# A ragged neighbour list made one stream through DRAM, and a table split subtracted on TensorE

### Which function is being tuned?

```python
src = concatenate([s, d, loop]); dst = concatenate([d, s, loop])   # then sorted by dst
feat = concatenate([x[dst], x[src] - x[dst]], axis=-1)
msg = feat @ W.T + b                                  # W: 128 x 256
out = segment_max(msg, dst, num_segments=6250)
x = layernorm(x + where(isfinite(out), out, 0.0))
```

### What was edited?

The ragged lists of the 125 partitions are written to a DRAM buffer, one row of `STRIDE` = 304 words each; their lengths are exchanged through DRAM; and each of the 128 partitions computes at which place of the concatenated stream its own chunk of 112 columns begins (92 new ones and 20 that overlap the chunk before). Three gathers of 112 words fetch the pieces of up to three rows that make up a chunk, and VectorE adds them. `LIST` falls from 168 to 112, so there are 14 list blocks for 21. The table's split into three bf16 parts moves: before, ScalarE cast and VectorE subtracted in SBUF; now TensorE subtracts each part in PSUM by a matmul with minus the identity, and ScalarE copies all three parts out of PSUM. The fills of the parts' last partitions move from VectorE to GpSimd. The core of the diff:

```diff
-    LIST = 21 * SLOTS
+    LIST = 14 * SLOTS
+    OVERLAP = REST
+    STEP = LIST - OVERLAP
+    LEAST = LIST // 2
+    LONGEST = 192
+    STRIDE = LONGEST + LIST
+    LOOKS = 3
+    assert STRIDE % 16 == 0 and OVERLAP >= REST - 1
...
     RING = 4
     STATIC_1, STATIC_2 = 31, 36
+    WINDOW_AT = 26
...
+            sp.wait_ge(s_zeros, 1)
+            zero_cols = zeros.bitcast(I32)[:, 0:STRIDE // 16]
+            for at, n in ((0, 1), ((HI + 1) * STRIDE, P + LOOKS - HI - 1)):
+                sp.dma_start(rests[at:at + n * STRIDE].rearrange("(a k) -> a k", a=16 * n), zero_cols[0:16 * n, :]
+                             ).then_inc(s_rest_zero, 16)
...
+            sp.wait_ge(s_rest_n, 2)
+            sp.dma_start(rest_counts.rearrange("(p a) -> p a", a=1), rest_all[:, :]).then_inc(s_counts, 16)
+            sp.wait_ge(s_counts, 16)
+            sp.dma_start(counts, bass.AP(tensor=rest_counts.tensor, offset=0, ap=[[0, P], [1, P]])
+                         ).then_inc(s_counts_back, 16)
+            sp.wait_ge(s_rest_list, 1)
+            sp.dma_start(rests[STRIDE:(HI + 1) * STRIDE].rearrange("(p k) -> p k", k=STRIDE), rest_bit[0:HI, 0:STRIDE]
+                         ).then_inc(s_rests, 16)
...
+            lowest_of = parts_sb[:, :, :, :].rearrange("p n l d -> p n (l d)").bitcast(F32)
+            pool.wait_ge(s_const, CONSTS)
+            for n in range(3):
+                if n:
+                    pool.wait_ge(s_lowest_parts, n)
+                pool.memset(lowest_of[96:P, n, :], LOWEST_PAIRS[n]).then_inc(s_lowest_parts, 1)
...
-            for k in range(BLOCK_LIST):
+            for k in range(WINDOW_AT):
+                gather_static(k)
+            pool.wait_ge(s_rest_zero, 32)
+            pool.wait_ge(s_rests, 16)
+            pool.wait_ge(s_look, 1)
+            for i in range(LOOKS):
+                pool.indirect_dma_start(
+                    out=window[:, i, :], out_offset=None, in_=rests.rearrange("(e a) -> e a", a=1),
+                    in_offset=bass.IndirectOffsetOnAxis(ap=look_i[:, i:i + 1], axis=0)).then_inc(s_window, 16)
+            for k in range(WINDOW_AT, BLOCK_LIST):
                 gather_static(k)
             pool.wait_ge(s_list, 1)
...
+            def take_part(n, g):
+                l0, l1 = group_lo(g)
+                if n:
+                    act.wait_ge(s_left[n - 1], g + 1)
+                act.copy(parts[n][0:HI, l0:l1, :].rearrange("p l d -> p (l d)"),
+                         p_B[g % 4][0:HI, 0:(l1 - l0) * D]).then_inc(s_part[n], 1)
...
-            def cast_part(n, c):
-                l0, l1 = CHUNK_LO[c], CHUNK_LO[c + 1]
-                act.wait_ge(s_B, CHUNK_GROUPS[c + 1])
-                if n:
-                    act.wait_ge(s_rest0, c + 1)
-                act.wait_ge(s_lowest_parts, 1)
-                act.copy(parts[n][0:HI, l0:l1, :], M[0:HI, l0:l1, :]).then_inc(s_part[n], 1)
-
+            act.wait_ge(s_lowest_parts, 3)
             take_xT(0)
-            for g in range(GROUPS):
+            for g in range(GROUPS + 2):
                 if g + 1 < GROUPS:
                     take_xT(g + 1)
-                take_B(g)
-                if g in (4, 8):
-                    count_act(g // 4)
-            for c in range(CHUNKS):
-                cast_part(0, c)
-            for c in range(CHUNKS):
-                cast_part(1, c)
+                if g < GROUPS:
+                    take_B(g)
+                    take_part(0, g)
+                if 1 <= g <= GROUPS:
+                    take_part(1, g - 1)
+                if g >= 2:
+                    take_part(2, g - 2)
+                if g in (3, 7):
+                    count_act(g // 4 + 1)
...
+                if g >= 4:
+                    pe.wait_ge(s_part[2], g - 3)
                 for l in range(l0, l1):
-                    mm = pe.matmul(p_B[g % 2][0:HI, (l - l0) * D:(l - l0 + 1) * D], xT[:, l, :], w2T,
-                                   start=True, stop=True)
+                    mm = pe.matmul(p_B[g % 4][0:HI, (l - l0) * D:(l - l0 + 1) * D], xT[:, l, :], w2T,
+                                   start=l == l0, stop=True, skip_group_check=True)
                 mm.then_inc(s_pB, 1)
 
+            def take_off(n, g):
+
+                l0, l1 = group_lo(g)
+                pe.wait_ge(s_part[n], g + 1)
+                if n == 0:
+                    pe.wait_ge(s_B, g + 1)
+                pe.matmul(p_B[g % 4][0:HI, 0:(l1 - l0) * D], minus_bf[0:HI, 0:HI],
+                          parts[n][0:HI, l0:l1, :].rearrange("p l d -> p (l d)"),
+                          start=False, stop=True, skip_group_check=True).then_inc(s_left[n], 1)
+
+            pe.wait_ge(s_minus, 1)
             transpose_x(0)
             for g in range(GROUPS):
                 if g + 1 < GROUPS:
                     transpose_x(g + 1)
                 project_B(g)
+                if g >= 1:
+                    take_off(0, g - 1)
+                if g >= 2:
+                    take_off(1, g - 2)
+            take_off(0, GROUPS - 1)
+            take_off(1, GROUPS - 2)
+            take_off(1, GROUPS - 1)
...
-            lowest_of = parts_sb[:, :, :, :].rearrange("p n l d -> p n (l d)").bitcast(F32)
             mark(dve.tensor_scalar(low_row[:, :], part_f[:, :], float(LOWEST_ROW), None, ALU.add))
-            for n in range(3):
-                mark(dve.memset(lowest_of[96:P, n, :], LOWEST_PAIRS[n]))
-            settle()
-            dve.sem_inc(s_lowest_parts, 1)
             dve.wait_ge(s_dst_lo, 16)
...
-            def split(n):
-                for c in range(CHUNKS):
-                    l0, l1 = CHUNK_LO[c], CHUNK_LO[c + 1]
-                    dve.wait_ge(s_part[n], c + 1)
-                    if n == 0:
-                        dve.wait_ge(s_table[c], 16 * SPLITS)
-                    left, signal = (M, s_rest0) if n == 0 else (parts[2], s_part[2])
-                    dve.tensor_tensor(left[0:HI, l0:l1, :], M[0:HI, l0:l1, :], parts[n][0:HI, l0:l1, :],
-                                      ALU.subtract).then_inc(signal, 1)
-                if n == 0:
-                    dve.wait_ge(s_rest0, CHUNKS)
...
-                mark(dve.tensor_scalar(t[:, 0:LIST], v[:, 0:LIST], 8192, None, ALU.bitwise_and))
-                mark(dve.tensor_scalar(list_key[0:HI, :], v[:, 0:LIST], 8191, None, ALU.bitwise_and))
+                dve.tensor_scalar(t[:, 0:STRIDE], v[:, 0:STRIDE], 16383, None, ALU.bitwise_and).then_inc(s_rest_list, 1)
+
+                chain(dve.memset(column_one, 1.0))
+                dve.wait_ge(s_counts_back, 16)
+                chain(dve.tensor_tensor_scan(before, column_one, counts, 0.0, ALU.mult, ALU.add))
+                mark(dve.tensor_scalar(masked[:, LOOKS, :], column_i[:, :], part_f[:, 0:1], None, ALU.is_lt))
+                chain(dve.tensor_tensor(before, before, counts, ALU.subtract))
+                chain(dve.tensor_scalar(reaches, before, chunk[:, 0:1], 0.0, ALU.is_le, ALU.add,
+                                        accum_out=reached_n[:, 0:1]))
+                mark(dve.memset(masked[:, 0, 0:1], 0.0))
+                mark(dve.tensor_tensor(masked[:, 0, 1:P], reaches[:, 1:P], counts[:, 0:P - 1], ALU.mult))
+                mark(dve.tensor_tensor(masked[:, 1, :], reaches, counts, ALU.mult))
+                mark(dve.tensor_copy(masked[:, 2, 0:1], counts[:, 0:1]))
+                mark(dve.tensor_tensor(masked[:, 2, 1:P], reaches[:, 0:P - 1], counts[:, 1:P], ALU.mult))
+                chain(dve.tensor_tensor(masked[:, LOOKS, :], masked[:, LOOKS, :], counts, ALU.mult))
+                chain(dve.tensor_reduce(rest_at[:, :], masked, AX_X, ALU.add))
+                mark(dve.tensor_scalar(reached_n[:, :], reached_n[:, :], float(STRIDE), None, ALU.mult))
+                chain(dve.tensor_scalar(rest_at[:, 0:LOOKS], rest_at[:, 0:LOOKS], -1.0, chunk[:, 0:1], ALU.mult, ALU.add))
+                chain(dve.tensor_scalar(rest_at[:, 0:LOOKS], rest_at[:, 0:LOOKS], float(-LIST), float(LONGEST),
+                                        ALU.max, ALU.min))
+                chain(dve.tensor_scalar(look[:, :], look[:, :], reached_n[:, 0:1], float((P + LOOKS - 1) * STRIDE),
+                                        ALU.add, ALU.min))
+                chain(dve.tensor_tensor(look[:, :], look[:, :], rest_at[:, 0:LOOKS], ALU.add))
+                dve.tensor_scalar(look_i[:, :], look[:, :], 0.0, float((P + LOOKS) * STRIDE - LIST), ALU.max, ALU.min
+                                  ).then_inc(s_look, 1)
+                mark(dve.tensor_tensor(viol[0:1, 4 * LO + 4:4 * LO + 5], before[0:1, HI - 1:HI],
+                                       counts[0:1, HI - 1:HI], ALU.add))
                 settle()
-                dve.tensor_scalar(list_key[0:HI, :], list_key[0:HI, :], float((LO + 1) * TILE), part_f[0:HI, 0:1],
-                                  ALU.min, ALU.max
-                                  ).then_inc(s_list, 1)
```

(112 more changed lines are left out.)

### What does the profiler show before the change?

How to read it: one execution, slowest core, us unless ns; L and a number is a source line. 1 busy time by engine, 2 the same in 40 slices (tenths; PEclk the granted TensorE clock), 3 DMA queues, 4 the chain that set the end, 5 groups by cost and what they waited for, 6 DMA issues and landing times.

```text
span 1017.3 us, 11755 instructions
## 1 busy us (share of the span) xinstructions
PE 714.6 (70%) x3167; PEld 349.6 (34%) x3167; DVE 826.8 (81%) x1462; ACT 529.6 (52%) x862; POOL 691.9 (68%) x696
## 2 busy tenths in 40 slices
PE   3510399846779687667898888788888999764530
PEld 3510234313334243233343434333343445542320
DVE  5989699999999999999877777776767687776564
ACT  2753266634546445445575656656555777631212
POOL 2377777437777787765677665775656777777773
PEclk7755599987999989989999999999999999965555
DMA  8621111101111111111123232322223224522322
GB/s 237 190 58 11 40 50 48 34 21 44 47 48 47 46 42 42 39 42 32 42 51 95 85 91 84 109 93 81 86 83 89 53 52 124 105 66 78 82 72 66
DMA packets 35336, 71.40 MB, mean 70 GB/s; under 512 B 12178, under 2 KB 19792, under 8 KB 35005
## 3 DMA queue, kind: packets, MB, share of 16 engines
q0 software_dynamic: 21520, 42.33, 16.9%
q1 hardware_dynamic: 13749, 28.28, 8.9%
HBM read 52.51 MB, written 18.87 MB: 70 GB/s over the span
## 4 chain that ended last, share of the span: by engine, by line
PE 25%; DVE 22%; issue 8%; POOL 8%; ACT 2%; DVEq 0%; DMA 0%; ACTq 0%; POOLq 0%
PE p_pair L745 18%; POOL mid L500 8%; DVE mid L1207 7%; DVE mid L1153 5%; PE p_dot L731 5%; DVE mid L1134 2%; PE p_turn L719 1%; ACT mid L612 1%; DVE mid L1051 1%; DVE mid L1053 1%; DVE mid L1055 1%; DVE mid L1050 1%; DVE order L1095 0%; DVE order L1098 0%; DMA mid<-table,stage 0%
## 5 line engine op out<-in xcount | busy, mean ns | idle before, releaser
L745 PE MATMUL p_pair<-mid,parts_sb 126*128 126x500 bf16 (+1 forms) x1950 | 523.4, 379 | 124.4 <-DVE mid L1207 113.2
L612 ACT ACTIVATE mid<-p_dot,code_bias 126x500 bf16<-126x500 f32 (+1 forms) x650 | 428.4, 662 | 315.3 <-PE p_dot L731 314.3
L500 POOL DMA_INDIRECT mid<-table,stage x400 | 420.3, 1051 | 172.4 <-issue 115.1
L1207 DVE TENSOR_TENSOR mid<-mid,p_pair 128x1000 f32<-128x1000 f32 (+1 forms) x312 | 359.9, 1154 | 110.1 <-PE p_pair L745 88.8
L745 PEld LDWEIGHTS p_pair<-mid,parts_sb 126*128 126x128 bf16 x1950 | 159.3, 100 | 390.1 <-ACT mid L612 203.0
L731 PE MATMUL p_dot<-mid,code_w 126*126 126x500 bf16 (+3 forms) x650 | 246.1, 379 | 0.0
L500 POOL DMA_INDIRECT mid<-table,list_key x168 | 159.9, 952 | 78.4 <-issue 46.6
L731 PEld LDWEIGHTS p_dot<-mid,code_w 126*126 126x126 bf16 (+1 forms) x650 | 91.9, 142 | 69.3 <-issue 8.4
L1134 DVE TENSOR_TENSOR mid<-mid 125x512 f32<-125x512 f32 x100 | 55.7, 557 | 41.2 <-DMA mid<-table,stage 39.4
L487 POOL DMA_INDIRECT keys_sb<-keys_dram,pos_i x50 | 51.4, 1028 | 39.2 <-DVE pos_i L916 24.4
L1153 DVE SCALAR_TENSOR_TENSOR mid<-mid,cap 128x128 f32<-128x128 f32 x168 | 59.1, 352 | 5.2
(11 more groups left out here) (194 smaller groups left out, 504.1 us busy)
## 6 DMA issues: line engine op xcount, KB each, us to landing
history<-mid SPq DMA_DIRECT2D x21, 512.0 KB, 2.6
mid<-table,stage POOLq DMA_INDIRECT x400, 2.6
big<-in_x_dram SPq DMA_DIRECT2D x1, 2800.0 KB
mid<-table,list_key POOLq DMA_INDIRECT x168, 2.5
out_dram<-M SPq DMA_DIRECT2D x12, 224.0 KB
big<-in_x_dram SPq DMA_DIRECT2D x3, 672.0 KB
table<-M SPq DMA_DIRECT2D x3, 672.0 KB
mid<-in_dst_dram SPq DMA_DIRECT2D x1, 1078.0 KB
```

The lines of the kernel that those rows point to most:

```text
L500: pool.indirect_dma_start(out=rows[k % RING][:, u, :], out_offset=None, in_=source, in_offset=bass.IndirectOffsetOnAxis(ap=index, axis=0)) ...
L612: act.activation(hot[n % 4][0:CODES, 0:w], p_dot[n % 2][0:CODES, 0:w], ACT.Relu, bias=code_bias[0:CODES, 0:1]).then_inc(s_hot, 1)
L745: mm = pe.matmul(p_pair[pair % 2][:, t % 2, 0:w], parts[m][0:CODES, LO - 1 - t, :], hot[n % 4][0:CODES, 0:w], start=(m == 0), stop=(m == 2))
L1207: dve.tensor_tensor(a, a, p_pair[pair % 2][:, :, 0:w], ALU.max).then_inc(s_maxed, 1)
```

### What were the times without the change?

| | |
|---|---|
| measured time, median of 2 runs | 1023.14 us (1021.87 to 1024.41) |
| the profiled execution's own time | 1019.06 us |
| its span | 1017.3 us |
| VectorE busy | 826.8 us (81%) |
| TensorE busy | 714.6 us (70%) |
| GpSimd busy | 691.9 us (68%) |
| ScalarE busy | 529.6 us (52%) |

### What happened to the run time?

New time over old: 0.9413, so faster.

The changed kernel takes 961.85 us (median of 2 runs, 960.31 to 963.39) against 1023.14 us: a ratio of 0.9413, 95% interval 0.9383 to 0.9443. The forecast was 966 us, 948 to 988. The profiled span fell from 1017.3 to 958.6 us.

A forecast was written before the change was run, and what follows sets the result against it. Engines hand work to each other through the matching, then GpSimd's gathers alone set the end, with the ending's groups binding after the cut. 1023 - 50 (tail) - 7 (head), matching's savings and bookkeeping cancelling, gave 966 us, range 948 to 988.

The forecast's parts named there:

- GpSimd alone sets the end: Behind the matching, from 910 us on, GpSimd issues a gather about every 1.25 us; VectorE is busy 6 us of each 10.
- the schedule leaves 6 blocks for the ending instead of 13: When matching ends VectorE's schedule has served 65 blocks, so 13 were left before and 6 are now.
- the 56 gathers are worth 70 us of GpSimd: In the tail, the 56 gathers removed, at 1.25 us each, save 70 us of GpSimd's time.
- The ending's gain of 50 us: The tail behind the matching becomes about 78 us for 129, a gain near 50 us.
- the time GpSimd needs behind the matching, put at 35 us: In the ending, GpSimd is done with its gathers some 35 us after the matching.
- The forecast's own pace: GpSimd's pace in the tail: a gather about every 1.25 us, one block of eight in 10 us.
- 35 us for seven groups without a gather beside them: After GpSimd is done, seven groups of the ending remain, about 5 us each by estimate, 35 us.
- 8 for the end: Last part of the ending: 8 us of normalizing and storing.
- The matching, booked at zero: In the matching, 56 list steps becoming about seven static folds save some 5 us; the stream's new bookkeeping costs about 5.
- The head's gain of 7 us: At the head VectorE loses 14.2 us of subtractions and three 2.73 us fills, counted little; ScalarE's copies take some back: 7.
- 8 to 10 had been set aside: At the head, ScalarE's two further copies a group delay the second count VectorE waits for, taking back 8 to 10 us.
- The round trips through DRAM stall VectorE and GpSimd: Before block 26 stalls lose the lead of four blocks; matching stretches beyond the tail's gain, about 1045 us; slower: 0.04 to 0.02.

### Why the prediction held, and which of its terms were wrong

The main cause of the gain from 1023.1 to 961.9 us is that seven of 78 blocks of work exist no more. With the list cut from 168 to 112 columns (the entries behind them dropped) and nothing else changed the kernel took 971.5 us against 1022.2 on the same chip, 50.7 us of gain. The other half of the change, the table's split moved from VectorE to TensorE, took it alone to 1009.6 us, 12.7 us of gain. The new bookkeeping costs about 3.4 us by the trace: with the split alone the matching ran 11.4 us ahead of the old kernel where the whole change ran 8.0 ahead.

In what follows the matching is the part in which TensorE picks one source per table tile, up to 888.8 us before and 864.9 after, and the ending is all behind it.

- **"GpSimd alone sets the end": right for the kernel before.** Before, GpSimd issued 91 gathers at 1.25 us behind the matching, 117 us of an ending of 128.5. Now 37 gathers take 48 us.
- **That the schedule leaves 6 blocks for the ending instead of 13, and that the 56 gathers are worth 70 us of GpSimd: right, but only through the count of blocks.** GpSimd's time behind the matching fell by 69 us. Taking away gathers as such gives nothing: with the gathers of seven list blocks left out, all of VectorE's steps kept and its schedule unchanged, the kernel took 1025.4 us, 90 gathers were still left for an ending of 131.0 us, and GpSimd had stood still for 83 us in one piece, since it may be only four buffers ahead. With seven empty blocks taken out of VectorE's count the ending had 39 gathers and took 97.8 us. In all eight kernels the ending goes with the gathers issued in it: 127 to 131 us with 89 to 92, 102.4 with 45, 94 to 98 with 37 to 39.
- **The ending's gain of 50 us: the right direction, too large.** It was 34.8 us, from 128.5 to 93.7. The term that was mis-sized is the time GpSimd needs behind the matching, put at 35 us: 37 gathers were left, which took 48 us. The forecast's own pace would have said so: 117 us less 70 are 47. Six blocks are 48 gathers, and GpSimd was only 11 of them ahead when the matching ended. The other terms, 35 us for seven groups without a gather beside them and 8 for the end, make 43, against 45.6 us measured. That they came near is in part luck: behind the last gather TensorE ran five full groups and not seven, in 31.0 us that begin with the landing and folding of that gather's block, and the last, half group and the end took 14.6. Those groups come 4.83 us apart in the chain, by TensorE at the 1.2 GHz level, a granted clock of 0.50. The Trainium skill, "TensorE: Matmul & The Clock Gate", Part 1, says that the throttled state is the default and that activity releases it. The trace agrees in part. The clock is 1.00 from 740 to 780 us, where the matching keeps TensorE busy for 40.0 of 40 us, and 0.50 in the ending before, where it was busy for 9.79 of 20. But it also stayed at 0.50 in the ending after, where TensorE was busy for 25.38 of 31 us, and from 873 to 881 us for 8.00 of 8.
- **The matching, booked at zero (5 us less work, 5 us of bookkeeping): wrong.** It became 12.3 us shorter. The step that failed was to price a list block by VectorE's busy time. Eight dependent steps hold VectorE for 3.06 us, in which TensorE runs out of its two pair buffers; in the trace before TensorE then idled 2.05 us, and three matmuls took up to 1.46 us instead of 0.80. Seven times 2.05 us are already 14.4. With the steps of seven list blocks left out and all gathers kept, the matching ended 13.9 us earlier; with the list cut it was 16.9 us. About 1 us of each is a head that happened to be shorter; the rest, 13 and 15.6 us, is more than twice and about three times the 5 us that were booked.
- **The head's gain of 7 us: too small.** It was 11.6 us at the first operation of the matching. The subtractions gave their 14.2 us. The extra copies ahead of ScalarE's count lengthened VectorE's wait from 1.45 to 6.99 us, but with an earlier start of the counting only 3.5 us of that were lost, and 8 to 10 had been set aside.
- **Moving the blocks instead of removing them was no substitute.** With nothing removed and VectorE serving a block for every 4.46 pairs instead of 4.9, the kernel took 1014.5 us: 26.1 us less in the ending, 21.8 us more in the matching.
- **"The round trips through DRAM stall VectorE and GpSimd", the way to a slower kernel: they did so only mildly.** GpSimd waited 23.3 us for VectorE to work out the places to look at, before its block 26. The matching lost 5 us of its lead there, of which 1.6 came back.

So the total came near because errors cancelled, which is luck: 7 + 0 + 50 = 57 us were summed, and 11.6 + 12.3 + 34.8 = 58.7 us were there in the profiled spans (61.3 in the median times). The ending was put 15 us too high, the matching and the head together 17 us too low.

### What carries over to other kernels?

Where two engines share a short ring and one of them serves by a fixed count, price a block of work as a whole and in each stage by what it stops there; taking away only one engine's share can give nothing (here leaving out 56 gathers alone gave 0 us, leaving out their 56 steps alone 16 us by the time and 13 by the profiled span, and cutting both with their blocks 51 us). Read what will be left for the last stage off the schedule, in counts, and multiply that by the stage's own pace. And an engine that feeds TensorE should be away for less time than the buffers between them cover: the price is TensorE's wait, and its clock behind it, not the busy time of the operation.

### What did the runs show of the hardware?

- The granted clock fell where TensorE idled between pieces of work. Where VectorE was away for two list blocks in a row, TensorE idled 5.49 us and the clock of that stretch of 20 us was 0.76; from 740 us on, behind the list, it was 1.00. In the kernel before, three matmuls behind an idle time of 2.05 us took 1.46 us in one place, and 0.80 as ever in others.
- Of the ending's 4.83 us per group at the 1.2 GHz level, 2.0 us go to the bias, a float32 matmul of one row with 512 columns, as much as to the four 128x128 projections.
- An indirect gather of 128 rows of 512 bytes costs GpSimd 1.25 us (a median of 0.94 busy, 0.30 before the next), whether it reads the table by fixed or by list keys or the history, where nothing else holds it; some take longer, so that the means of the busy time are 1.05, 0.95 and 1.00 us. Landing takes a median of 2.5 to 2.6 us. The Trainium skill, "DMA: Bandwidth & Descriptors", "Anatomy of one DMA — SWDGE (gpsimd) path", fits 2.0 us plus the bytes at 436 GB/s, an estimate of 2.15 us for these 64 KB; the trace shows somewhat more.
